# Gated cross-attention block: the copy of maxima ahead of queries, and VectorE's side work between two maxima

**Trace summary.** One profiled execution on the slowest core, in us unless ns is written; L12 is line 12 of the kernel. 1 busy time (PEld: TensorE's weight loads), 2 busy tenths in 40 slices (PEclk: granted clock), 3 DMA queues, 4 the chain that ended last, 5 costly groups with the idle time before them and its releaser, 6 DMA issues.

```text
span 218.2 us, 7956 instructions
## 1 busy us (share of the span) xinstructions
PE 201.6 (92%) x3008; PEld 138.6 (63%) x3008; DVE 170.4 (78%) x494; ACT 125.6 (58%) x237; POOL 130.3 (60%) x207
## 2 busy tenths in 40 slices
PE   7978889899899998988999999899899999999994
PEld 2334557576576656665766766667486687668764
DVE  4799648888898889699798989995679667876652
ACT  1787347867857857946976955455225324522540
POOL 7695798679769758899989895848210111011000
PEclk9999979999999999999999999999999999999999
DMA  6986936451247446220120120000001101110111
GB/s 165 182 161 117 255 102 146 110 159 30 63 117 141 118 99 124 70 53 0 31 57 3 25 66 3 3 3 3 0 2 53 48 0 48 48 48 0 48 48 48
DMA packets 25313, 15.25 MB, mean 70 GB/s; under 512 B 3135, under 2 KB 23712, under 8 KB 25280
## 3 DMA queue, kind: packets, MB, share of 16 engines
q1 hardware_dynamic: 23520, 14.32, 27.8%
q10 hardware_dynamic: 1152, 0.25, 0.6%
q0 software_dynamic: 608, 0.23, 0.6%
HBM read 9.54 MB, written 2.10 MB: 53 GB/s over the span
## 4 chain that ended last, share of the span: by engine, by line
PE 67%; DVE 17%; issue 5%; DMA 5%; POOL 3%; ACT 1%; DVEq 0%; ACTq 0%; POOLq 0%
PE pAV L1179 12%; PE pAV L1095 11%; DVE rden L843 7%; PE pAV L1103 6%; PE pST L1171 6%; PE pS L1055 6%; PE pS L1171 6%; PE pST L1071 4%; DVE nmax L774 4%; DMA headv<-in_headv_dram 3%; PE pS L1130 3%; PE pST L1066 2%; PE pT L1055 2%; PE pT L994 2%; PE pST L1080 2%
## 5 line engine op out<-in xcount | busy, mean ns | idle before, releaser
L444 POOL TENSOR_TENSOR PT<-PT 104x256 f32<-104x256 f32 x64 | 46.8, 731 | 22.1 <-ACT PT L573 21.8
L573 ACT ACTIVATE PT<-pST 104x768 f32<-104x768 f32 x64 | 48.4, 810 | 17.8 <-PE pST L1080 17.8
L843 DVE RECIPROCAL rden<-pAV 128x128 f32<-128x128 f32 x32 | 30.6, 956 | 18.9 <-PE pAV L1103 18.8
L774 DVE TENSOR_REDUCE nmax<-pS 128x4 bf16<-128x312 f32 x96 | 43.9, 467 | 0.3 <-PE pS L1130 0.3
L457 POOL TENSOR_TENSOR vx<-CV,headv 104x384 f32<-104x384 f32 x32 | 32.5, 1017 | 3.1 <-issue 3.1
L1055 PE MATMUL pS<-KM,QM 128*128 128x312 bf16 x84 | 24.9, 304 | 6.5 <-DVE nmax L774 6.4
L517 POOL TENSOR_TENSOR frstd<-fveps,minus_half 128x4 f32<-128x4 f32 x6 | 6.0, 1008 | 40.6 <-DVE fveps L791 40.6
L1095 PE MATMUL pAV<-PT,vx 104*32 104x128 f32 x768 | 28.2, 281 | 1.6 <-POOL vx L457 0.6
L1179 PE MATMUL pAV<-w2T,r 128*128 128x128 f32 x240 | 28.3, 275 | 0.0
L1179 PEld LDWEIGHTS pAV<-w2T,r 128*128 128x128 f32 x240 | 27.6, 192 | 0.5 <-issue 0.5
L650 ACT ACTIVATE r<-pS 128x512 f32<-128x512 f32 x16 | 9.6, 597 | 30.4 <-PE pS L1171 30.4
(11 more groups left out here) (157 smaller groups left out, 346.4 us busy)
## 6 DMA issues: line engine op xcount, KB each, us to landing
CV<-in_ctx_dram SPq DMA_DIRECT2D x24, 104.0 KB
KM<-KXb SPq DMA_DIRECT2D x28, 78.0 KB, 2.4
out_dram<-X SPq DMA_DIRECT2D x7, 256.0 KB, 2.3
CV<-in_ctx_dram SPq DMA_DIRECT2D x12, 100.0 KB
QM<-QTb SPq DMA_DIRECT2D x28, 32.0 KB, 1.9
CV<-in_ctx_dram SPq DMA_DIRECT2D x16, 52.0 KB
C<-in_ctx_dram SPq DMA_DIRECT2D x1, 616.0 KB
X<-in_x_dram SPq DMA_DIRECT2D x2, 256.0 KB, 3.7
```

Source lines behind the costliest of these rows:

```text
L444: nc.gpsimd.tensor_tensor(PT2[b % 2][:, pair], PT[b % 2][:, pair, 0], PT[b % 2][:, pair, 1], ALU.add).then_inc(s_PT2, 1)
L573: nc.scalar.activation(PT[b % 2][:, pair].rearrange("r g j q -> r g (j q)"), st[0:JR, pair, 0:NJ * SQ], ACT.Exp, scale=float(D) ** -0.5).t ...
L774: nc.vector.tensor_reduce(nmax[b % 2][:, g, 0:GH], pMaxima[g][:, 0:GK].rearrange("p (j v k) -> p v j k", j=NJ, k=KJ), AX.XY, ALU.max, nega ...
L843: nc.vector.reciprocal(rden[:], pAV[:, SQ:2 * SQ]).then_inc(s_rden, 1)
```

**Old kernel.**

- median of three runs: 221.14 us
- the profiled execution: its time, its span: 220.38 us, 218.2 us
- TensorE, matmul: 201.6 us busy (92%)
- VectorE: 170.4 us (78%)
- GpSimd: 130.3 us (60%)
- ScalarE: 125.6 us (58%)
- chain that ended last: TensorE 67%, VectorE 17%, issue 5%, DMA 5%, GpSimd 3%, ScalarE 1%
- VectorE waiting for the denominators, before the reciprocal: 18.8 us, 26 times, longest 1.6 us

**Computes.**

```python
q = layernorm(x); k = v = ctx                        # 32 x 128 x 128, 32 x 77 x 128
energy = einsum('nqhd,nkhd->nhqk', q, k)             # 16 heads of 8
energy = where(mask == 0, -1e20, energy)
att = softmax(energy / sqrt(128), axis=3)
x = x + tanh(g_xattn) * (einsum('nhql,nlhd->nqhd', att, v) @ w_out.T + b_out)
z = layernorm(x)
h = bitlinear(z, w_fc) + gate * (z @ v.T @ fast_b.T @ u.T)
r = maximum(h, 0)
x = x + tanh(g_ffn) * bitlinear(r * r, w_proj)       # bitlinear: round(w / mean|w|) to -1, 0, 1, times mean|w|
```

**Modification.** ScalarE copies the transposed maxima (`nmaxT`) ahead of its query pieces in steps 2 and 3; the query piece of element 9 goes from step 2 to step 3. On VectorE, `weights(i)` goes from the end of step i, ahead of the next step's first maximum, to a place after step i's first maximum, and `group_pieces(i)` goes there from its place ahead of the reciprocal.

```diff
-EARLY_Q = {0: (4, 5, 6), 1: (7,), 2: (8, 9)}
+EARLY_Q = {0: (4, 5, 6), 1: (7,), 2: (8,), 3: (9, 10)}
...
-                for b in q_of(i):
+                for b in q_of(i) if i not in (2, 3) else ():
                     queries(b)
                 if keys_of(i) is not None:
                     expanded_keys(keys_of(i))
...
                     nc.scalar.activation(nmaxT[i % 2][:], pMaxT, ACT.Copy).then_inc(s_nmaxT, 1)
+                for b in q_of(i) if i in (2, 3) else ():
+                    queries(b)
...
             def step(i):
                 if batch(i):
                     maxima(i, 0)
+                weights(i)
+                group_pieces(i)
                 for b in stats_of(i):
                     statistics(b)
...
-                group_pieces(i)
                 if batch(i - VALUES_LATE):
...
                 if i == 4:
                     fill_queries(0, (2, 3))
-                weights(i)
                 if i == TURN_FC:
                     fc_weights()
```

**Outcome.** The kernel now needs 2.5% more time.

The changed kernel takes 225.85 us (median of five runs, 224.39 to 226.91) against 221.14 us before (219.65 to 226.29): a ratio of 1.0253, 95% interval 1.0220 to 1.0287. It is slower, and outside the predicted range. Some executions run longer at a lower granted clock (226.29 us of the kernel before), and the ratios compare the others.

What follows compares the result with a forecast made beforehand. Bounds: TensorE's wait for the copy at the start, a VectorE-TensorE loop in steps 9 to 30. 221.1 - 1.0, the loop about 0 (-3.2 + 2.1 + 1.1), up to 1 us more from clock and upper run: 219.6 us, 217.3 to 221.6.

Steps and rivals of the forecast that it cites:

- the term for the variance: Steps 24 and 25: moved feed-forward pieces delay the second maximum, where the variance alone takes over 1.1 us; 0.9 and 0.2 more.
- The start: Steps 2 and 3: with ScalarE's copy of maxima first, TensorE's whole 0.97 us wait in step 2 is saved.
- Savings in steps 10, 12, 14, 16, 18, 19 and 22: Weight pieces leave VectorE's loop ahead of the first maximum: about 0.6, 0.6, 0.2, 0.6, 0.4, 0.4, 0.4, together 3.2 us.
- Paid again in steps 9, 13, 17 and 21: Weight pieces now delay the second maximum, for which TensorE waits: 0.6, 0.5, 0.6, 0.4 us, together 2.1 us.
- The strongest way to a slower kernel: Delays behind the second maximum cost in full in every transposing step, ordinary steps save only 0.2 us each; 223 us.

**Why the prediction was wrong.**

**The main cause.** One VectorE operation of 128x4 elements, the sum of variance and epsilon for the first feed-forward group in step 24, was held up by GpSimd. It took 4.51 us in the changed kernel, 1.12 us before, and takes 0.17 us unhindered. It stood ahead of the second maximum, for which TensorE then waited 4.65 us before it could transpose keys; and TensorE came back at the lower clock (granted 0.66 over 120 to 130 us, 1.00 before). Steps 24 and 25 took 16.01 us instead of 9.15 us, 6.86 us more, in a kernel whose span grew by 5.5 us. With the whole change kept and that one operation done as a reduction (0.16 us; epsilon left out for these elements), the kernel took 219.37 us instead of 225.85 us, a ratio of 0.9953 (0.9923 to 0.9982) to the kernel before instead of 1.0253.

**What held it up.** Between the maxima the sum waited for a gap between GpSimd's operations. It needed 0.17 us where it met one: with the variance alone moved there in the kernel before (220.41 us, ratio 1.0000, 0.9983 to 1.0017), and in the changed kernel with GpSimd's rounding pieces put later (gap of 0.85 us). In the changed kernel itself the row had none, and the sum took 4.51 us, until the row ended. It lasted until then in its old place, ahead of the reciprocal, too: 3.10 us with the variance put back in the changed kernel, which then took 221.92 us, and 3.08 us with the weight pieces moved alone, 222.95 us. So neither the new place nor the unbroken row makes the whole loss; the place decides who waits behind the sum. Ahead of the reciprocal the stall made step 24 7.07 us long, between the maxima 10.68 us.

For the old place the account isn't complete. There the sum starts behind the gap (at 120.90 us in the kernel before, the gap ended at 119.59 us), and in the kernel before it got through after 1.12 us although no gap followed. Why it took nearly three times as long where the gap was missing stays open.

**What closed the gap.** Moving the weight pieces alone did. That it is step 22's saving is read from the step lengths: it became 3.58 us instead of 3.98, while GpSimd's row of a step with a rounding piece takes 3.99 us (from 114.54 to 118.53 us). Before, the first exponentials of step 24 came at about 119.51 us, 0.04 us ahead of the end of GpSimd's rounding piece (119.55 us); in the changed kernel they came at about 119.35 us, and the piece ended at 119.81 us, so GpSimd had work in hand. The time saved on one engine removed the slack of another.

**The step that failed** is the term for the variance: the feed-forward pieces "delay the second maximum of steps 24 and 25, where the variance alone takes over 1.1 us", put at 0.9 and 0.2 us. It measured 5.58 and 1.28 us. The 1.12 us in the profile before was taken for the operation's length. Most of it was a wait, and the profile said so: the same operation on the same 128x4 elements took 0.61 us in step 30 and 0.17 us in the loop at 162.81 us. The place itself, which the term priced at 1.1 us, costs next to nothing: with the reduction standing there the two steps took 4.97 and 4.26 us, 5.10 and 4.05 us before. That the time without the stall, 219.37 us, lies near the forecast of 219.6 us is partly luck: other terms missed as well.

**The other terms:**
- The start: the prediction kept the 0.97 us for which TensorE waited for the copy of maxima. Measured: 0.07 us between the two traces, and 220.28 us with ScalarE's part alone (ratio 0.9987, 0.9956 to 1.0018; 0.97 us would be 0.9956). The copy does go ahead, but where TensorE's granted clock was low early (0.50 from 16 to 20 us, in the changed kernel and with ScalarE's part alone), TensorE came to the copy so late that the queries' input was ready as well. The start differs between traces by more than the term: step 8's reciprocal came at 52.08 to 53.53 us in three traces without the copy moved, at 52.80 to 56.84 us in five with it. A wait in a single trace, in a stretch whose clock differs from run to run, was booked as a sure gain.
- Savings in steps 10, 12, 14, 16, 18, 19 and 22: forecast 3.2 us, measured 2.78 us. The prediction argued that an ordinary step keeps 0.3 to 0.5 us, and then entered 0.6 us for steps 10, 12 and 16; they gave 0.59, 0.54 and 0.69 us. Step 19 became 0.23 us longer instead of 0.4 us shorter, because its comparison of projection weights, of the same kind as the stalled sum, took 1.24 us instead of 0.48 us beside a GpSimd rounding piece.
- Paid again in steps 9, 13, 17 and 21, where TensorE waits for the second maximum before it transposes queries: forecast 2.1 us, measured 2.71 us. Steps 9, 13 and 17 came as forecast (0.59 or 0.60 us); step 21 cost 0.93 us, its comparison 1.05 us instead of 0.48 us.
- Not forecast: 1.21 us saved in steps 26 to 31, where the feed-forward pieces no longer stand ahead of the reciprocal. With the stall taken away these steps still took 0.99 us less than before, about what that kernel gains in all (ratio 0.9953).
- The strongest way to a slower kernel was named as the full cost of the pieces behind the second maximum, 223 us. The kernel is slower for another reason: the stall.

**What to carry to other kernels.**

When a small operation shows very different durations in one trace (here 0.17, 0.61 and 1.12 us), suspect a wait inside the instruction, which moves with what runs beside it: find the engine whose work ends where it ends before moving it. Work that GpSimd can hold up shouldn't stand ahead of something that TensorE waits for; another form of it can be worth more than another place (here 6.5 us against 3.9 us for the old place). And a step made shorter for one engine can leave another without a gap: look at every engine's row of work against the new step length.

**What the runs showed of the hardware.**

- Two tensor-scalar operations of VectorE, SBUF to SBUF, stayed in execution beside GpSimd's two-input operations: 4.51, 3.10 and 3.08 us instead of 0.17 us for 128x4 elements, 1.24 us instead of 0.48 us for 128x512. The tensor-reduce form took 0.16 us under the same row, and the maxima, reductions from PSUM, kept their 0.47 us. Not every such pair is held up: in the changed kernel a tensor-scalar operation of 128x1 took 0.14 us beside a rounding piece (at 93.62 us), and in the kernel before the one of 128x512 took its 0.48 us beside GpSimd's power of 128x4 elements (at 102.06 us).
- The Trainium skill, "SBUF — State Buffer", section "Who interferes with whom", says that VectorE's tensor-scalar operations can run in a mode that takes the SBUF port pair shared with GpSimd, an exclusive lock, and that a reduction never contends on trn2. These traces agree: 4.51 us against 0.16 us in the same place. The same section of the Trainium skill says that the later one is blocked until the first one's instruction finishes. Here the sum waited past the ends of five GpSimd operations, from 119.81 to 122.5 us, and ended with the sixth; the measurement decides.
- Open: in the kernel before, the same sum got through after 1.12 us, at 122.02 us, between two GpSimd operations without a gap in the records (the bias began at 121.93 us, and the operation ahead of it ended at 121.98 us). The second group's sum, of 0.61 us, ended in the same way at 145.59 us, 0.03 us behind the end of one GpSimd operation and 0.08 us behind the start of the next. What decides whether it gets in at such a boundary wasn't found.
- TensorE's granted clock fell from 1.00 (2.4 GHz) to 0.50 (1.2 GHz) within its idle time of 4.65 us in step 24, and was 0.50 or 0.51 from 124 to 130 us: the values then took 1.44 us in the chain instead of 0.79 us, the denominators 0.90 instead of 0.44 us, which is 1.11 us in that step alone. With the stall gone it stayed at 1.00.
